# Filter stages with one float32 matmul per Toeplitz block in place of six bfloat16 matmuls

**Trace summary.** How to read it: one execution, slowest core, us unless ns; L and a number is a source line. 1 busy time by engine, 2 the same in 40 slices (tenths; PEclk the granted TensorE clock), 3 DMA queues, 4 the chain that set the end, 5 groups by cost and what they waited for, 6 DMA issues and landing times. The chain is left out here.

```text
span 598.2 us, 7901 instructions
## 1 busy us (share of the span) xinstructions
PE 445.6 (74%) x2665; PEld 338.6 (57%) x2665; DVE 486.9 (81%) x697; ACT 380.4 (64%) x444; POOL 162.2 (27%) x197
## 2 busy tenths in 40 slices
PE   3337787777787777677666769999917879999994
PEld 3125554555555555454444449898915657766663
DVE  4439998989899989898877774345999998999997
ACT  2169998989899989894988883333214454344431
POOL 6000000000000000602043134343262556656665
PEclk9759999999999999998787659897966998999999
DMA  8979896969695969875000017888000000000001
GB/s 230 178 163 205 183 196 139 198 123 199 139 201 119 199 129 183 303 131 64 1 1 1 0 21 100 119 109 118 12 2 2 0 11 8 19 19 19 18 19 37
DMA packets 56571, 58.55 MB, mean 98 GB/s; under 512 B 6264, under 2 KB 53704, under 8 KB 56032
## 3 DMA queue, kind: packets, MB, share of 16 engines
q1 hardware_dynamic: 55600, 57.70, 49.2%
q10 hardware_dynamic: 944, 0.53, 0.3%
HBM read 55.79 MB, written 7.10 MB: 105 GB/s over the span
## 5 line engine op out<-in xcount | busy, mean ns | idle before, releaser
L1278 DVE TENSOR_TENSOR ring_lo<-arena,ring_hi 84x2048 fp32r<-84x2048 f32 x56 | 215.6, 3887 | 32.3 <-ACT ring_hi L1133 18.5
L1144 ACT ACTIVATE ring_hi<-arena 84x2048 fp32r<-84x2048 f32 x42 | 162.1, 3925 | 16.1 <-DMA arena<-in_x_dram 8.9
L1486 PE MATMUL ps<-ring_lo,w_hi 128*128 128x512 f32 x224 | 67.5, 423 | 57.9 <-DVE ring_lo L1278 57.8
L1480 PE MATMUL ps<-ring_hi,w_hi 128*128 128x512 f32 x224 | 90.8, 405 | 20.0 <-ACT ring_hi L1133 18.0
L1480 PE MATMUL ps<-ring_hi,w_lo 128*128 128x512 f32 x224 | 90.0, 402 | 0.0
L1486 PEld LDWEIGHTS ps<-ring_lo,w_hi 128*128 128x128 f32 x224 | 38.6, 191 | 86.5 <-DVE ring_lo L1278 81.0
L1579 PEld LDWEIGHTS ps<-arena 128*128 128x128 bf16 x1152 | 78.1, 173 | 2.6 <-issue 1.3
L783 DVE COPY_PREDICATED arena<-arena,ps 128x512 f32<-128x512 int32 x99 | 72.1, 734 | 7.7 <-ACT arena L614 0.7
L1579 PE MATMUL ps<-arena 128*128 128x64 bf16 x1152 | 78.3, 232 | 0.0
L1067 POOL MEMSET arena<- 64x1536 f32 x8 | 10.7, 1377 | 233.7 <-DVE ring_lo L1278 233.5
L949 PE MATMUL ps<-w_hi,ring_hi 128*128 128x512 f32 x132 | 59.8, 453 | 7.5 <-DVE arena L783 7.4
(11 more groups left out here) (176 smaller groups left out, 647.0 us busy)
## 6 DMA issues: line engine op xcount, KB each, us to landing
arena<-in_x_dram SPq DMA_DIRECT2D x192, 196.0 KB
arena<-toeplitz_copies SPq DMA_DIRECT2D x48, 192.0 KB, 7.6
toeplitz_copies<-toeplitz_rows SPq DMA_DIRECT2D x1, 4572.0 KB
out_dram<-h SPq DMA_DIRECT2D x14, 128.0 KB, 2.4
arena<-in_L_tok_W_dram SPq DMA_DIRECT2D x1, 1176.0 KB, 6.5
con<-in_constants_dram SPq DMA_DIRECT2D x1, 297.5 KB, 2.9
arena<-in_L_attn_W_proj_dram ACTq DMA_DIRECT2D x1, 256.0 KB, 6.7
arena<-in_L_attn_W_filt_dram ACTq DMA_DIRECT2D x1, 192.0 KB, 6.9
```

Source lines behind the costliest of these rows:

```text
L1144: act.activation(hi_chunk[0:ROWS, r], x_chunk[0:ROWS, u, :, k * CK:(k + 1) * CK], ACT.Copy).then_inc(high_parts_ready, 1)
L1278: dve.tensor_tensor(lo_chunk[0:ROWS, r], x_chunk[0:ROWS, u, :, k * CK:(k + 1) * CK], hi_chunk[0:ROWS, r].bitcast(F32), ALU.subtract).then_ ...
L1480: ins = pe.matmul(ps[:, u, :], w[:, a:a + HID], ring_hi[:, r, j * GT:(j + 1) * GT], start=(k == 0 and j == 0 and w is w_hi), stop=False)
L1486: ins = pe.matmul(ps[:, u, :], w_hi[:, a:a + HID], ring_lo[:, r, j * GT:(j + 1) * GT], start=False, stop=(k == NCK - 1 and j == CK - 1))
```

**Old kernel.**

- median of 3 runs: 597.5 us (596.08 to 598.92)
- span of the profiled execution: 598.2 us
- PE busy (matmuls): 445.6 us, 74%
- DVE busy: 486.9 us, 81%
- ACT busy: 380.4 us, 64%
- POOL busy: 162.2 us, 27%
- filter stages: first to last Toeplitz matmul: starts from 353.0 to 435.8 us
- Toeplitz matmuls: 1152, of 128 x 64 columns

**Reference program.**

```python
x = jnp.einsum('btw,wvs->btvs', X, W_proj)          # 64 images, 65 tokens, 128 channels, 4 projections
pe = _positional_encoding(T, W)
f = jnp.einsum('tw,wvs->tvs', pe, W_filt)           # a filter for each channel and stage
...
Ff = jnp.fft.rfft(f, axis=0)
y = x[..., 0]
for i in range(STAGES):                             # 3 stages
    Fy = jnp.fft.rfft(y, axis=1)
    y = jnp.fft.irfft(Fy * Ff[None, :, :, i], n=n, axis=1) * x[..., i + 1]
```

**Patch.** Filter rows are stored and loaded as float32 (4 bytes a value in place of three parts of 2 bytes), and each Toeplitz product is one float32 matmul on the unsplit data. The instructions that made the parts (on ScalarE, VectorE and GpSimd, for filters and for data) and their semaphores are gone. The blocks are zeroed and the weights of the first stage loaded without the last quarter being held back, since the weights no longer overlap the data in SBUF. TensorE's loop over the stages is written out. Loads, groups and the multiplications stay in order.

```diff
-        TW = 3 * P * CQ
-        toep = arena[:, 0:NQ * TW // 2].bitcast(BF16).rearrange("p (q n) -> p q n", q=NQ)
-
-        XO = NQ * TW // 2 - 2 * G8 * B
+        TW = P * CQ
+        toep = arena[:, 0:NQ * TW].rearrange("p (q n) -> p q n", q=NQ)
+
+        XO = 11264
+        assert NQ * TW <= XO
...
-        toep_rows = nc.dram_tensor("toeplitz_rows", [ST, 2, NQ, RHO, 3, CQ], BF16, kind="Internal").ap()
-
-
-        toep_copies = nc.dram_tensor("toeplitz_copies", [ST, 2, NQ, COPIES, RHO, 3, CQ], BF16, kind="Internal").ap()
+        assert a0 <= arena.shape[1]
+
+        toep_rows = nc.dram_tensor("toeplitz_rows", [ST, 2, NQ, RHO, CQ], F32, kind="Internal").ap()
+
+
+        toep_copies = nc.dram_tensor("toeplitz_copies", [ST, 2, NQ, COPIES, RHO, CQ], F32, kind="Internal").ap()
...
-                    toep[s0:s0 + COPIES, 2 * pair:2 * pair + 2, half * TOK * 3 * CQ:(half + 1) * TOK * 3 * CQ],
-                    bass.AP(src.tensor, offset=src.offset + (TOK - 1 - w * COPIES) * 3 * CQ,
-                            ap=[[(RHO - 1) * 3 * CQ, COPIES], [COPIES * RHO * 3 * CQ, 2], [1, TOK * 3 * CQ]])
+                    toep[s0:s0 + COPIES, 2 * pair:2 * pair + 2, half * TOK * CQ:(half + 1) * TOK * CQ],
+                    bass.AP(src.tensor, offset=src.offset + (TOK - 1 - w * COPIES) * CQ,
+                            ap=[[(RHO - 1) * CQ, COPIES], [COPIES * RHO * CQ, 2], [1, TOK * CQ]])
...
-        def pool_parts_c(pool, n0, n1):
-            for n in range(n0, n1):
-                pool.wait_ge(part_b_ready, n + 1)
-                pool.tensor_tensor(parts[:, 2, n % PARTS], xs_m[:, n], parts[:, 1, n % PARTS], ALU.subtract).then_inc(part_c_ready, 1)
...
-            sp.wait_ge(prepared_by_vector, V_FC)
-            sp.wait_ge(prepared_by_scalar, A_FB)
+            sp.wait_ge(prepared_by_vector, V_FZERO)
+            sp.wait_ge(prepared_by_scalar, A_F)
             with nc.allow_non_contiguous_dma(reason="padded filter rows of 16 channels"):
-                sp.dma_start(toep_rows.rearrange("i a q r k c -> (i a q) (r k c)")[:, 0:(TOK - 1) * 3 * CQ], f_zero
+                sp.dma_start(toep_rows.rearrange("i a q r c -> (i a q) (r c)")[:, 0:(TOK - 1) * CQ], f_zero
                              ).then_inc(toeplitz_rows_stored, 16)
                 for i in range(ST):
                     sp.dma_start(
-                        toep_rows[i, :, :, TOK - 1:2 * TOK - 1].rearrange("a q r k c -> r (a q) (k c)"),
-                        f_parts[:, i * 2 * NQ:(i + 1) * 2 * NQ].rearrange("p n k c -> p n (k c)")).then_inc(toeplitz_rows_stored, 16)
-
+                        toep_rows[i, :, :, TOK - 1:2 * TOK - 1].rearrange("a q r c -> r (a q) c"),
+                        f_rows[:, i * HID:(i + 1) * HID].rearrange("p (n c) -> p n c", c=CQ)).then_inc(toeplitz_rows_stored, 16)
+
+            sp.wait_ge(prepared_by_vector, V_WPLO)
...
-            sp.wait_ge(toeplitz_blocks_zeroed, 2 * NQ - 1)
-            for pair, half in ((0, 0), (0, 1), (1, 0)):
-                load_toeplitz(sp, 0, pair, half)
-
-            sp.wait_ge(part_c_ready, 2)
-            load_toeplitz(sp, 0, 1, 1)
+            sp.wait_ge(toeplitz_blocks_zeroed, 2 * NQ)
+            for pair in range(2):
+                for half in range(2):
+                    load_toeplitz(sp, 0, pair, half)
...
-                pool.memset(toep[half * TOK:(half + 1) * TOK, q, other * TOK * 3 * CQ:(other + 1) * TOK * 3 * CQ
-                                 ].bitcast(F32), 0.0).then_inc(toeplitz_blocks_zeroed, 1)
...
-            pool_parts_c(pool, 0, 2)
-            pool.wait_ge(part_c_ready, 2)
-            zero_slot(NQ - 1, 0)
-            pool.wait_ge(toeplitz_blocks_zeroed, 2 * NQ)
-            pool_parts_c(pool, 2, ST * NS8)
...
-            act.activation(f_parts[:, :, 0], f_sums, ACT.Copy).then_inc(prepared_by_scalar, 1)
-            act.wait_ge(prepared_by_vector, V_FREST)
-            act.activation(f_parts[:, :, 1], f_rest_n, ACT.Copy).then_inc(prepared_by_scalar, 1)
+            act.activation(f_rows, ps[0:TOK, F_BANK, 0:ST * HID], ACT.Copy).then_inc(prepared_by_scalar, 1)
...
-            for st in range(ST):
-                for g in range(NS8 + 1):
-                    n = st * NS8 + g
-                    if g < NS8:
-                        if st:
-                            act.wait_ge(stage_output_ready, n - NS8 + 1)
-                        elif g == 0:
-                            act.wait_ge(class_token_gpsimd, 10)
-                        if n >= PARTS:
-                            act.wait_ge(convolved, n - PARTS + 1)
-                        act.activation(parts[:, 0, n % PARTS], xs_m[:, n], ACT.Copy).then_inc(part_a_ready, 1)
-                    if g:
-                        act.wait_ge(rest_ready, n)
-                        act.activation(parts[:, 1, (n - 1) % PARTS], xs_m[:, n - 1], ACT.Copy).then_inc(part_b_ready, 1)
...
-            dve.wait_ge(prepared_by_scalar, A_FA)
-            prep(dve.tensor_tensor(f_rest_n, f_sums, f_parts[:, :, 0], ALU.subtract))
-            dve.wait_ge(prepared_by_scalar, A_FB)
-            dve.wait_ge(prepared_by_vector, V_FREST)
-            prep(dve.tensor_tensor(f_parts[:, :, 2], f_rest_n, f_parts[:, :, 1], ALU.subtract))
...
-            def rest(n):
-
-                if n >= NS8:
-                    dve.wait_ge(stage_output_ready, n - NS8 + 1)
-                dve.wait_ge(part_a_ready, n + 1)
-                dve.tensor_tensor(xs_m[:, n], xs_m[:, n], parts[:, 0, n % PARTS], ALU.subtract).then_inc(rest_ready, 1)
...
-            for n in range(PARTS):
-                rest(n)
-
             for n in range(ST * NS8):
                 multiply(n)
-                if n + PARTS < ST * NS8:
-                    rest(n + PARTS)
             experts_vector(dve)
...
-            toep_v = toep.rearrange("p q (t k c) -> p q t k c", k=3, c=CQ)
-            with pe.Fori(0, ST) as st:
+            toep_v = toep.rearrange("p q (t c) -> p q t c", c=CQ)
+            pe.wait_ge(toeplitz_blocks_zeroed, 2 * NQ)
+            for st in range(ST):
                 for g in range(NS8):
-                    q = g // 2
-                    if g == 4:
-                        pe.wait_ge(toeplitz_blocks_zeroed, 2 * NQ)
+                    n = st * NS8 + g
                     if g % 4 == 0:
                         pe.wait_ge(toeplitz_loaded[g // 4], st * T_LOADED + T_LOADED)
-
-                    pe.wait_ge(part_a_ready, st * NS8 + (g + 1))
+                    if st:
+                        pe.wait_ge(stage_output_ready, n - NS8 + 1)
                     b, v0 = g * G8 // VB, g * G8 % VB
                     rows = select[:, v0:v0 + G8].unsqueeze(2).to_broadcast([P, G8, B])
-                    bank = ps[:, g, :].rearrange("p (c b) -> p c b", c=G8)
-                    pe.matmul(bank, carry[:, bass.ds(st, 1), b, :].rearrange("p o n -> p (o n)"), rows, start=True, stop=False,
+                    pe.matmul(ps[:, g, :].rearrange("p (c b) -> p c b", c=G8), carry[:, st, b, :], rows, start=True, stop=False,
                               skip_group_check=True)
-                    for j, ready in enumerate((part_a_ready, part_b_ready, part_c_ready)):
-                        if j:
-                            pe.wait_ge(ready, st * NS8 + (g + 1))
-                        for c in range(G8):
-                            for k in range(3 - j):
-                                ins = pe.matmul(ps[:, g, c * B:(c + 1) * B], toep_v[:, q, :, k, (g % 2) * G8 + c],
-                                                parts[:, j, g % PARTS, c * B:(c + 1) * B], start=False,
-                                                stop=(c == G8 - 1 and j == 2), skip_group_check=True)
+                    for c in range(G8):
+                        ins = pe.matmul(ps[:, g, c * B:(c + 1) * B], toep_v[:, g // 2, :, (g % 2) * G8 + c],
+                                        xs_m[:, n, c * B:(c + 1) * B], start=False, stop=(c == G8 - 1), skip_group_check=True)
                     ins.then_inc(convolved, 1)
             experts_tensor(pe)
```

More of the change, by code:

```diff
@@ L46 @@
 NS8 = HV // G8
-PARTS = 4
 E = 16
@@ L146, in build @@
         pos_raw = arena[0:TOK, a0:a0 + HID]; a0 += HID
[L147 to L150, removed]
+        f_rows = arena[0:TOK, a0:a0 + ST * HID]; a0 += ST * HID
+        f_zero = arena[0:ST * 2 * NQ, a0:a0 + (TOK - 1) * CQ]; a0 += (TOK - 1) * CQ
         assert a0 <= 2 * XG
@@ L165, in build @@
         PO = X3 + NT * HID
-        parts = arena[:, PO:PO + 3 * PARTS * G8 * B // 2].bitcast(BF16).rearrange("p (k g n) -> p k g n", k=3, g=PARTS)
-        assert PO + 3 * PARTS * G8 * B // 2 <= arena.shape[1]
         a0 = PO
@@ L177, in build @@
         cls_a = arena[:, a0:a0 + ST * P // 2].bitcast(BF16).rearrange("p (i n) -> p i n", i=ST); a0 += ST * P // 2
-        assert a0 <= PO + 3 * PARTS * G8 * B // 2
-        toep_rows = nc.dram_tensor("toeplitz_rows", [ST, 2, NQ, RHO, 3, CQ], BF16, kind="Internal").ap()
```

(58 more changed lines are left out.)

**Predicted.** The prediction took TensorE with its weight reload to bound filter stages one and two, and VectorE stage three. Savings of 22, 3 and 1 us made 26, lowered to 24 for a possibly slower group: 573 us, between 565 and 583 us.

**After the run.** Slower: a run takes 0.93% more time than it did.

The changed kernel took 604.2 us (median of 15 runs, 601.2 to 607.6) beside 598.1 us for the kernel before on the same chips: 1.0093 of its time, with a 95% interval of 1.0072 to 1.0113. It is slower by about 6 us, where 573 us had been forecast. (The ratio is not the quotient of the two medians, which is 1.0103; both say about 1%.) One run of all those reported here, 611.4 us with the first experiment's edit, was of the slower kind that the chip shows now and then, and its ratio leaves it out. The profiled execution spans 603.8 us.

The account below looks back on a forecast made before the run.

Parts of the forecast that it names:

- the term for the group: Filter stages, each group on TensorE: eight float32 matmuls and the class-token matmul in place of 48 matmuls, taken as 1.7 us.
- upper estimate: Filter group on TensorE: eight float32 matmuls at 0.27 us, 2.1 us, with the class-token matmul 2.5 us at most.
- The strongest counter-case: Filter stages: weights at a 64-byte stride make each matmul 0.5 us, a group 4.4 us, about 617 us; slower given 0.04.
- The rest of the sum: Filter part: stages one and two, about 17 us each, save 22 us; stage three loses four splits, 3 us; first split, 1 us.
- two thirds of the reload's 14.5 us: Weight reload between filter stages: transfers fall from 192 KB to 128 KB, so 14.5 us becomes 9.7 us, say 10.
- the 1 us for the split ahead of the first group: Start of the filter part: the first data split ahead of TensorE goes, saving 1 us.

Follow-up runs that it names:

- the first experiment: The changed kernel plus 16 wide bfloat16 matmuls (512 columns) into a free bank before the first filter group; 605.0 us, ratio 1.0081 to the kernel before.

**Why the prediction was wrong.**

**The main cause.** A float32 product of 64 columns takes 0.42 us in this stream (3.35 us for eight), and six bfloat16 products took 0.39 us (3.10 us for 48 matmuls). The change traded 48 cheap matmuls for eight that cost slightly more together, so TensorE stayed the bound, now in all three stages: 24 groups of 3.77 us and the last multiplication, 93.4 us, where the kernel before needed 86.7 us. The clock has a part of its own in this: under the bfloat16 stream TensorE got to full clock, and a group took 3.31 us with 0.22 us for its class-token matmul; under the float32 stream it stayed at half clock, where that matmul takes 0.43 us. So 0.21 of the 0.46 us that a group lost is the class-token matmul, and about 0.25 us the products. That the filter part lost 6.7 us and not 24 times 0.46, 11 us, is because the kernel before also waited for the reload of its weights and, in the third stage, for VectorE. With four bfloat16 matmuls in the place of each float32 one, on the same data with the same transfers and waits (its outcome is of bfloat16 precision and four times too large), the filter part took 64.4 us (349.41 to 413.76) and the kernel 575.0 us.

**Why 0.42 us: two bounds of one height.** One is the clock: the float32 stream began at a granted clock of 0.50 and stayed there, and at that clock a product takes 0.41 us even with its weights adjacent (3.31 us for eight). The other is how the weights lie, 64 bytes apart: with the clock brought to 1.00 by a burst of wide matmuls, eight products with strided weights took 3.31 us as well. Each of the two taken away alone changed the products of a group by no more than 0.04 us, and the kernel stayed no faster than before: 605.0 us with the burst, 601.2 us (one run) with adjacent weights, beside 598.1 us. With both away they took 1.73 us, 0.22 us a product, and the kernel 591.8 us, 1.1% faster than before. (The kernels with adjacent weights read the filter's values at wrong places; they price a layout and don't compute the filter.) The stride shows in the weight loads themselves: at full clock one record took 308 ns with strided and 192 ns with adjacent weights. The 1.73 us lasted for the eight groups of the first stage only: the clock fell back in the next group, after a wait of 2.4 us for the weights. The Trainium skill, in "TensorE: Matmul & The Clock Gate", section "Weight-path perf modes", says that the fast way to load weights isn't used for float32; the runs agree only in part. At a clock of 0.50 four bfloat16 matmuls in a product's place took 0.25 us (2.01 us for 32) and the float32 product 0.41 us; at full clock with adjacent weights the float32 product took 0.22 us, which is no more than the four bfloat16 ones, and no run takes this cause apart from others. In "SBUF — State Buffer", section "Door 1: The DMA port swizzle", it says that consecutive reads of one 16-byte line run at full bandwidth and that each step to a new line costs extra; the step from 0.22 to 0.41 us at full clock, with a float32 value every 64 bytes, agrees. For bfloat16 no such cost came to light: the four matmuls of 0.25 us had their weights 64 bytes apart too, but adjacent ones weren't tried beside them.

**The step that failed** is the term for the group. The prediction took six float32 matmuls of this shape from the prologue, 0.27 us each, and called that an upper estimate because they ran short and early. It was in fact the most favourable case in the trace. The prologue's stretch of the kernel before shows it (stretch, length, busy time and count of the matmuls, the same of the weight loads, granted clock, DMA share, GB/s):

```profile
18.40:20.00 1.60, 1.55 (x12) 1.42 (x12) 1.00 1.01 148
```

They ran at full clock, with weights in adjacent columns (`wf_two[:, k * P:(k + 1) * P]`), and the burst with adjacent weights gives about the same (0.22 us; the six of the prologue include the latency of the last, 0.28 us). A weight load took 192 ns in both. That they ran early made them no dearer, as the granted clock of 1.00 shows, and the layout of their weights is not that of the filter's. The term measured 3.77 us where 1.7 us was assumed and 2.5 us held for the upper estimate. No row supported going from 2.5 down to 1.7 us.

**The strongest counter-case** named the stride of 64 bytes and a product of 0.5 us, with 617 us. Its size was near (0.42 us, 604.2 us) and its mechanism half of the truth: the stride is one of the two bounds, but taking it away alone gained nothing. All that was slower together had been given 4%.

**The rest of the sum** was right in kind but never came into play. It said that with a short group two stages would be bound by the reload of the weights, about 17 us each with a reload of 10 us, and stage three by VectorE. The four-bfloat16 kernel shows it: from the end of its fourth group (358.8 us) to the next stage (368.9 us) are 10.1 us, its two stages took 19.4 and 19.0 us at 2.2 us a group, and the multiplications of its stage three took 23.5 us (390.22 to 413.76) where the prediction had 23.7 us. That two thirds of the reload's 14.5 us came out nearly right was luck in part: only the landing shrank with the bytes, from 11.13 to 6.86 us, while the issues ahead of it took 3.1 us in both kernels. Whether the 1 us for the split ahead of the first group was right isn't shown: the filter part began 1.5 us earlier, but between kernels that are alike up to there its start differs by as much as 3.7 us (347.4 to 351.1 us). Some 88 us of work taken off VectorE, ScalarE and GpSimd gained nothing that stands out from this scatter, since none of the three was the last to be waited for while TensorE took 3.8 us a group.

**What stays open.** Whether a kernel with adjacent weights would hold the full clock through all three stages if it never waited for the reload wasn't tried, nor was what it would cost to lay the filter's values so. Why the float32 stream doesn't bring the clock up as the bfloat16 one does stays open. Nor was it tried what lies under the bfloat16 matmul's 64.6 ns (3.10 us for 48), which is the same at both clocks.

**What to carry to other kernels.**

Price a new matmul from a row with the same type, the same stride of its weights and the same granted clock; a handful of matmuls elsewhere in the trace is only a price where all three agree. One float32 matmul for six bfloat16 ones of 64 columns was no gain at half clock or with weights 64 bytes apart, 0.41 to 0.42 us against 0.39 us; it would be one at full clock with adjacent weights, 0.22 us. When the removal of one suspected bound changes nothing, remove the second one together with it before acquitting either: two bounds of the same height hide each other.

**What the runs showed of the hardware.**

- A stream that keeps TensorE busy doesn't by itself raise its clock: the float32 products ran for 90 us at 0.50, busy 100% by the records, and with adjacent weights they stayed there as well, while the bfloat16 products of the kernel before, and those of the four-bfloat16 kernel, went from 0.50 to 1.00 within their first three groups. The Trainium skill, in "TensorE: Matmul & The Clock Gate", Part 1 on the clock gate, has sustained matmul work release the throttle; for this float32 stream the trace disagrees.
- Begun at full clock, the float32 stream kept it for 15.7 us with adjacent weights, in groups of 1.94 us. With strided weights it lost the clock during the second group after the burst.
- A bfloat16 matmul of 64 columns with its weight load took about the same time at both clocks (3.10 us for 48 at 0.50, 3.10 us at 1.00), while a bfloat16 matmul of 512 columns went from 0.43 to 0.22 us (1.71 to 0.87 us for four).
- A float32 product of 64 columns cost 0.42 us with strided weights at half clock and 0.41 us at full clock, 0.41 us with adjacent weights at half clock, and 0.22 us with adjacent weights at full clock. Its weight loads took 315, 308, 334 and 192 ns a record, in the same order.
